# First keys of layer 0: high parts of both row tiles first, and SyncE's context loads asked for after the input

**Profiler page.** The page is one execution under the profiler, slowest core; times in us unless marked ns, Lnnn a source line. Parts: engine busy times, 40 slices in busy tenths (PEclk is TensorE's granted clock), DMA queues, the critical chain, the costliest instruction groups (busy, mean ns, idle before and its releaser), DMA issues.

```text
span 174.9 us, 3518 instructions; the slowest of 8 cores (174.4 to 174.9 us)
## 1 busy us (share of the span) xinstructions
PE 159.5 (91%) x1090; PEld 139.7 (80%) x1090; DVE 141.3 (81%) x532; ACT 108.1 (62%) x332; POOL 53.6 (31%) x87
## 2 busy tenths in 40 slices
PE   4998969999999999999998999999999999898770
PEld 4987548579999999989998989789999867597650
DVE  1999987966988879999999899879799768678461
ACT  3094495679898966968896988363654553531410
POOL 7903536273843350703526000101311102001400
PEclk9999999999999999999999999999999999999996
DMA  4899999999699998600000000000000000000001
GB/s 96 236 309 293 359 344 175 150 166 294 196 240 320 289 301 280 204 4 0 2 0 4 0 0 6 0 2 0 4 0 0 0 4 0 0 0 4 2 0 60
DMA packets 6342, 18.98 MB, mean 109 GB/s; under 512 B 1772, under 2 KB 3380, under 8 KB 5812
## 3 DMA queue, kind: packets, MB, share of 16 engines
q0 software_dynamic: 2016, 10.75, 24.8%
q1 hardware_dynamic: 4308, 8.01, 15.4%
HBM read 20.59 MB, written 0.26 MB: 119 GB/s over the span
## 4 chain that ended last, share of the span: by engine, by line
PE 52%; DVE 21%; ACT 11%; DMA 7%; issue 4%; POOL 1%; DVEq 0%; ACTq 0%; POOLq 0%
PE ps L793 7%; PE ps L1867 7%; DMA w_q<-in_w_q 7%; PE ps L1882 4%; PE ps L921 4%; PE ps L891 4%; ACT a_p L371 3%; DVE a_q_stats L548 2%; PE ps L876 2%; PE ps L1918 2%; PE ps L823 2%; PE ps L906 2%; DVE a_top L652 2%; ACT a_px L373 2%; PE ps L923 2%
## 5 line engine op out<-in xcount | busy, mean ns | idle before, releaser
L234 POOL TENSOR_TENSOR a_q_rstd<-a_q_var,minus_half 128x8 f32<-128x8 f32 x8 | 13.3, 1658 | 33.9 <-DVE a_q_var L552 33.9
L371 ACT ACTIVATE a_p<-ps,a_top 128x256 f32<-128x256 f32 x32 | 15.4, 481 | 12.1 <-DVE a_top L653 12.0
L891 PE MATMUL ps<-work 128*128 128x256 f32 x64 | 20.0, 395 | 1.1 <-DVE a_kxT L601 1.1
L1253 POOL TENSOR_TENSOR late_rstd<-late_mv,minus_half 128x1 f32<-128x1 f32 x6 | 3.4, 570 | 55.9 <-DVE late_mv L1511 55.9
L58 PE MATMUL ps<-ident 128*128 128x128 f32 x114 | 16.6, 305 | 2.6 <-POOL ident L259 2.6
L921 PE MATMUL ps<-a_pT,work 128*128 128x256 f32 x64 | 17.4, 394 | 1.1 <-ACT a_pxT L385 1.1
L58 PEld LDWEIGHTS ps<-ident 128*128 128x128 f32 x114 | 15.8, 219 | 3.0 <-POOL ident L259 2.6
L793 PE MATMUL ps<-w_q,xs_parts 128*128 128x256 f32 x128 | 17.5, 289 | 0.7 <-DMA w_q<-in_w_q 0.6
L793 PEld LDWEIGHTS ps<-w_q,xs_parts 128*128 128x128 f32 x128 | 15.9, 190 | 1.9 <-DMA w_q<-in_w_q 1.0
L1867 PE MATMUL ps<-w_q,xs_parts 128*128 128x256 f32 x100 | 17.1, 296 | 0.0
L652 DVE TENSOR_REDUCE a_top<-ps 128x1 f32<-128x256 f32 x32 | 13.4, 419 | 3.9 <-PE ps L892 3.2
(11 more groups left out here) (246 smaller groups left out, 412.1 us busy)
## 6 DMA issues: line engine op xcount, KB each, us to landing
w_q<-in_w_q POOLq DMA_DIRECT2D x8, 512.0 KB, 14.3
late_up<-in_up SPq DMA_DIRECT2D x1, 2304.0 KB, 12.5
w_q<-in_up POOLq DMA_DIRECT2D x1, 2304.0 KB, 10.7
a_w_kv<-in_w_kv POOLq DMA_DIRECT2D x4, 512.0 KB, 12.6
a_w_kvx<-in_w_kvx SPq DMA_DIRECT2D x4, 512.0 KB, 9.1
a_w_out<-in_w_out POOLq DMA_DIRECT2D x1, 2048.0 KB, 18.8
late_down<-in_down SPq DMA_DIRECT2D x1, 1152.0 KB, 15.0
late_w_kv<-in_a_wkv SPq DMA_DIRECT2D x1, 512.0 KB, 10.2
```

Source lines behind the costliest of these rows:

```text
L234: nc.gpsimd.tensor_tensor(out, var, minus_half[0:rows, 0:columns], ALU.pow).then_inc(ready, 1)
L371: nc.scalar.activation(p[:, s, t], ps_s[:, t, 0:S], ACT.Exp, bias=top[:, s, t, 0:1], accum_out=total[:, s, t, 0:1])
L891: nc.tensor.matmul(ps_s[:, t, 0:S], qT[:, g % 2, 0, rows], kT[:, g, :], start=True, stop=True)
```

**Timings so far.**

| | before |
|---|---|
| time, median of 3 runs (us) | 177.05 |
| profiled execution, its own time (us) | 176.67 |
| span of its slowest core (us) | 174.9 |
| spans of the 8 cores (us) | 174.4 to 174.9 |
| granted TensorE clock, by core | 0.990 to 0.999 |
| PE busy | 159.5 us (91%) |
| DVE busy | 141.3 us (81%) |
| ACT busy | 108.1 us (62%) |
| POOL busy | 53.6 us (31%) |

**Reference program.**

```python
def _div_clamp_fp8(x, scale):
    y = jnp.clip(x / scale, -448, 448).astype(jnp.bfloat16).astype(jnp.float32)
    return y.astype(jnp.float8_e4m3fn).astype(jnp.float32)

def _fp8_linear_pertensor(x, wq, w_scale, in_scale):
    return jnp.einsum('bsi,oi->bso', _div_clamp_fp8(x, in_scale) * in_scale, wq) * w_scale

ln_out = _ln(hidden_states, ln_w, ln_b)
q  = _ln(_fp8_linear_pertensor(ln_out, wq, ...).reshape(b, s, g, hpg, d), ...)   # 8 groups of 2 heads
k  = _ln(_fp8_linear_pertensor(ln_out, wk, ...).reshape(b, s, g, d), ...)        # 8 groups of 128
qx = _ln(_fp8_linear_pertensor(ln_out, wqx, ...).reshape(b, s, g, hpg, d), ...)
kvx = jnp.einsum('bsi,oi->bso', cond, w_kv_x)                                    # 64 context rows
...
```

**Patch.** The first keys no longer take each row tile to its end in turn. They begin once the high parts of both contraction tiles are there, and multiply them for both row tiles; then they wait for the low parts and add those. The second contraction tile's high part, which VectorE writes, has a semaphore count of its own for that (`first_half_ready`, the former `y_half_ready`). The filling products before the first keys are 7 instead of 13. SyncE waits for the input to have landed before it issues the loads of the context and of the context's key weights. Everything else is as it was.

```diff
--- before.py
+++ after.py
@@ -166,8 +166,8 @@
         "params_in ctx_in w_kx_in w_vx_in w_k0_in w_k1_in w_v0_in w_v1_in w_out_in x_in consts_ready scales_ready "
         "exp_warmed blocks_zeroed")
     w_q_in = [sem(f"a0_w_q{g}_in") for g in range(G)]
-    (x_var_ready, x_rstd_ready, z_ready, zT_done, affine_ready, y_in_ready, y_half_ready, xq_ready, xs_hi_ready,
-     xs_ready) = semaphores("x_var_ready x_rstd_ready z_ready zT_done affine_ready y_in_ready y_half_ready xq_ready xs_hi_ready "
+    (x_var_ready, x_rstd_ready, z_ready, zT_done, affine_ready, y_in_ready, first_half_ready, xq_ready, xs_hi_ready,
+     xs_ready) = semaphores("x_var_ready x_rstd_ready z_ready zT_done affine_ready y_in_ready first_half_ready xq_ready xs_hi_ready "
                             "xs_ready")
     (k_done, k_var_ready, k_rstd_ready, k_shift_ready, k_norm0_ready, k_norm1_ready, kT_done, kT0_ready, kT1_ready, v_done,
      v0_ready, v1_ready) = semaphores("k_done k_var_ready k_rstd_ready k_shift_ready k_norm0_ready k_norm1_ready kT_done "
@@ -207,6 +207,7 @@
     def sync(sp):
         sp.dma_start(x[:], P["x"][0].rearrange("(p t) d -> p t d", p=128)).then_inc(x_in, 16)
         sp.dma_start(params[:], P["params"]).then_inc(params_in, 16)
+        sp.wait_ge(x_in, 16)
         sp.dma_start(ctxT[:].rearrange("p t a s -> p (t a s)"), P["ctxT"]).then_inc(ctx_in, 16)
         context_in(0, w_kx_in)
 
@@ -287,7 +288,7 @@
 
             for kt in range(KT if i else 1):
                 if kt:
-                    act.wait_ge(y_half_ready, 1)
+                    act.wait_ge(first_half_ready, 1)
                 last = nc.scalar.activation(y_in[:, i, kt * S:(kt + 1) * S], ps_zT[kt], ACT.Identity,
                                             scale=in_affine[:, KINDS[i], kt, 0:1], bias=in_affine[:, KINDS[i], kt, 1:2])
             last.then_inc(y_in_ready, 1)
@@ -516,14 +517,14 @@
             dve.wait_ge(zT_done, 1)
             kind, kt = KINDS[0], 1
             nc.vector.tensor_scalar(y_in[:, 0, kt * S:(kt + 1) * S], ps_zT[kt], in_affine[:, kind, kt, 0:1],
-                                    in_affine[:, kind, kt, 1:2], ALU.mult, ALU.add).then_inc(y_half_ready, 1)
-            dve.wait_ge(y_half_ready, 1)
+                                    in_affine[:, kind, kt, 1:2], ALU.mult, ALU.add).then_inc(first_half_ready, 1)
+            dve.wait_ge(first_half_ready, 1)
 
         def first_input_high():
             dve.wait_ge(xq_ready, 1)
             kind, kt = KINDS[0], 1
-            tick(nc.vector.tensor_scalar(xs_hi[:, kind, kt, :], xq[:, 0, kt, :], in_scale[:, kind, kt:kt + 1], None,
-                                         ALU.mult))
+            nc.vector.tensor_scalar(xs_hi[:, kind, kt, :], xq[:, 0, kt, :], in_scale[:, kind, kt:kt + 1], None,
+                                    ALU.mult).then_inc(first_half_ready, 1)
 
         def input_rounded(i):
             dve.wait_ge(y_in_ready, i + 1)
@@ -534,7 +535,7 @@
         def input_low(i):
             dve.wait_ge(xs_hi_ready, i + 1)
             if i == 0:
-                settle()
+                dve.wait_ge(first_half_ready, 2)
             for kt in range(KT):
                 last = nc.vector.scalar_tensor_tensor(
                     out=xs_lo[:, KINDS[i], kt, :], in0=xq[:, i % 2, kt, :], scalar=in_scale[:, KINDS[i], kt:kt + 1],
@@ -824,11 +825,24 @@
                                         w_kvx[:, 1, c, kt], start=kt == 0, stop=kt == KT - 1)
             last.then_inc(vx_done, 1)
 
-        def keys(half):
-            pe.wait_ge((w_k0_in, w_k1_in)[half], 16)
-            pe.wait_ge(xs_ready, KINDS.index(K_IN) + 1)
-            for t in range(TT):
-                linear(ps[:, K_BANKS[half][t]], K_IN, t, w_kv[:, 0, half], k_done)
+        def first_keys():
+            pe.wait_ge(w_k0_in, 16)
+            pe.wait_ge(xs_hi_ready, 1)
+            pe.wait_ge(first_half_ready, 2)
+            for n, part in enumerate((xs_hi, xs_lo)):
+                if n:
+                    pe.wait_ge(xs_ready, 1)
+                for t in range(TT):
+                    for kt in range(KT):
+                        last = nc.tensor.matmul(ps[:, K_BANKS[0][t]], part[:, K_IN, kt, t * 128:(t + 1) * 128],
+                                                w_kv[:, 0, 0, kt], start=kt + n == 0, stop=kt + n == KT)
+                    if n:
+                        last.then_inc(k_done, 1)
+
+        def second_keys():
+            pe.wait_ge(w_k1_in, 16)
+            for t in range(TT):
+                linear(ps[:, K_BANKS[1][t]], K_IN, t, w_kv[:, 0, 1], k_done)
 
         def keys_transposed(half):
             pe.wait_ge(k_norm0_ready, half + 1)
@@ -948,10 +962,10 @@
             last.then_inc(out_done, 1)
 
         rows_transposed()
-        keep_busy(nc, ps[:, 0], ident, 13)
-        keys(0)
+        keep_busy(nc, ps[:, 0], ident, 7)
+        first_keys()
         queries(0)
-        keys(1)
+        second_keys()
         context_keys()
         values(0, 0)
         keys_transposed(0)
```

**Effect.** The edit cost 0.88% of the run time.

The changed kernel takes 178.80 us at the median against 176.88 us for the kernel before; the ratio is 1.0088, 95% interval 1.0070 to 1.0106. Predicted were 176.75 us and a range of 176.0 to 177.4.

What follows compares the result with a forecast made beforehand. Three things were taken to limit in turn, with VectorE busy almost without a gap; TensorE's lead of about 1.0 us counted only where VectorE waits, 0.32 us. So 177.05 - 0.3 = 176.75 us, range 176.0 to 177.4.

Steps and rivals of the forecast that it cites:

- The slower load is no danger: Later context key weights: issued near 4.7 us, landing by about 16.6, before the context keys want them at about 17.3.
- The strongest way to the other side: Context weights, asked for late behind a full queue, land at 18.6 us; context keys start 0.4 us later; time 177.45 us.
- 10.5 and 15.45 forecast: TensorE: first keys start near 10.5 us instead of 11.55; context queries end at 15.45 instead of 16.44.
- VectorE passes on little of this: TensorE gains about 1.0 us, but VectorE's statistics delay the keys' power, ending at 17.55; the chain gains 0.32 us.
- before 13.0 forecast: Query weights: later context loads leave their queue more room, so they are expected before 13.0 us.
- The gain that all this leaves: Whole kernel: later stages, filled with TensorE work, carry the chain's gain to the end, 177.05 - 0.3 = 176.75 us.
- one wait of 0.32 us: VectorE's context statistics, at 20.21 us after waiting 0.32 us for TensorE, can begin at 19.89.

**Why the prediction was wrong.**

The prediction was 176.75 us, a small gain; the kernel measured 178.80 us against 176.88, 0.9% slower (interval 0.7% to 1.1%), outside the range.

**The main cause: the context key weights land too late.** With the new wait on its queue, SyncE asks for them only after the input is there, and on the slowest core of the profiled execution (core 4) they land at 19.5 us, where TensorE wants them at 17.4; it stands idle for 2.18 us. With the change complete but the context keys fed from weights that were already there, the kernel took 176.49 us, 0.5% under the kernel before (0.3% to 0.7%). With SyncE's wait alone in the kernel before, it lost 1.4% (0.9% to 1.9%).

**The step that failed** was this one: "The slower load is no danger": 4.7 us for the issue plus 11.9 us, the longest time to landing before, gave a landing at about 16.6. It was 19.5 on core 4: the issue came 0.9 us later than that, at 5.6, since the issue ahead of it took 1.3 us instead of 0.43, and the landing took 13.9 us, 2.0 us more. The time to landing was carried over as if it belonged to the transfer, but it changes with what else is queued. On the eight cores it had been 10.9 to 12.3 us for the later transfer, and rose to 12.2 to 14.5 us (up to 14.9 when the same kernel was run again, up to 15.7 with SyncE's wait alone). Asked for 3 us later on core 4 (5.6 for 2.6), the weights landed 4.7 us later (19.5 for 14.8). With 2.5 MB of value and query weights held back on the other queue, GpSimd's, they landed at 15.1 us, and took 9.6 to 11.4 us from issue to landing on the eight cores. Between 10 and 16 us GpSimd's queue had moved 1.00 MB beside 0.96 MB of SyncE's in the changed kernel, and 0.03 MB beside 1.09 MB with those weights held back. The Trainium skill, page "DMA: Bandwidth & Descriptors", section "Queues, rings and completion order", says that each DMA engine takes turns between the queues it has work for, a packet at a time; the near equal 0.96 and 1.00 MB between 10 and 16 us agree.

**The strongest way to the other side was the right mechanism at too small a size.** It had the context weights land 2 us later and put this at 0.4 us, from a landing at 18.6 us; its time, 177.45 us, lay just outside the stated range. The landing on the slowest core was 19.5 us, and the context keys started at 19.57 instead of 18.22 on the slowest core before, which is 1.35 us; the span went up by 1.3 us, from 174.9 to 176.2. The prediction read the landing of one core, while the time is that of the worst of eight, and they landed between 17.1 and 19.5 us in one execution. It also left out what such a wait does to the clock.

**The second term, which the prediction did not have: the granted clock.** In 10 of the 20 executions some core has a mean granted clock of 0.974 to 0.986, and these take 178.88 to 181.23 us; the other ten take 177.49 to 178.72 us, at the median 1.0 us over the kernel before. With the context keys fed from weights that were already there, no core was under 0.989 in any of 11 executions, so these lower clocks go with the wait for the context key weights. In the run with SyncE's wait alone the trace shows what stands behind such a mean: after 3.97 us idle the clock goes from 1.00 to 0.50 (1.2 of 2.4 GHz), and the context keys' eight products take 3.68 us instead of 1.94. The Trainium skill, page "TensorE: Matmul & The Clock Gate", section "What's actually happening", has the same two levels, the lower one after idleness; this trace agrees. For the changed kernel the clock was traced in a second profile of the same code: after a wait of 3.03 us its core 6 took 3.31 us for the same products. The length of the wait alone does not decide: the clock fell after 2.09 us in one case and stayed at 1.00 after 2.18 us in another.

**What was right.** The first keys start at 10.28 and the queries end at 15.53, against 10.5 and 15.45 forecast, and the second keys end at 17.39, 0.9 us sooner than on the slowest core before. VectorE passes on little of this, as forecast: GpSimd's power for the keys still ends at 17.4, and VectorE's next step behind the context keys' statistics, the query shift, starts no sooner than 20.55 us. The query weights landed at 10.4 us instead of 14.2 on this core (before 13.0 forecast), which is what SyncE's wait bought. The gain that all this leaves was sized at 0.3 us; with the wait for the context key weights gone it measured 0.5%, or 0.7 us by the medians. The prediction had counted one wait of 0.32 us on one core of one execution; over 11 executions the slowest core's span was 174.6 to 174.8 us, where in 23 of the kernel before on that chip it was 175.2 us or more.

**The regrouped keys are not the cause.** Alone (the high parts of both row tiles first, the shorter filling, but no wait on SyncE's queue) they measured 0.4% slower (0.0% to 0.7%), as TensorE then stood idle for up to 1.95 us ahead of the queries, and some core had a mean granted clock of 0.980 to 0.986 in 6 of 12 executions; with eight filling products in that gap they measured 0.1% slower (-0.1% to 0.2%), and no such core in 11 executions, on another chip. In the whole change the query weights come early and the gap is 0.41 us. That the clock falls in this gap itself was not traced; it is inferred from the means, and from their being gone once it was filled.

**Still open:** why SyncE's queue moves nothing for some 4 us after its issues. On core 4 of the changed kernel it was asked at 3.88 us for the context, and from 4 to 8 us only GpSimd's queue (q0) moved bytes:

```profile
q0 software_dynamic: 190, 0.71, 88.9%
```

On the seven other cores SyncE's queue (q1) moved at most 0.01 MB in that time. In the kernel before, where its loads are asked for from 1.7 us on, it moved 0.38 to 0.57 MB in the same stretch; on core 4:

```profile
q0 software_dynamic: 133, 0.50, 48.3%
q1 hardware_dynamic: 202, 0.40, 39.4%
```

So asking later cost this head start as well. With the value weights held back core 4 showed the same as the changed kernel (0.75 MB, again of GpSimd's queue alone), so they are not what holds it up. No run took the key weights or the first query weights off GpSimd's queue.

**What to carry to other kernels.**

A load's time from issue to landing is no property of the load. Before delaying one, add up what the other queues hold at its new place, and take the landing from the slowest core, not from one. What is bought for one load by holding another back must be checked at the other's own consumer, with its margin: here, on core 4, query weights won 3.8 us, of which 1.2 could be used, and the context weights lost 4.7 us, where they had 3.3 us to spare. A wait of some 2 us on TensorE can be paid a second time at the lower clock. Filling products are worth trying where such a wait may come: in a gap of up to 1.95 us they went with the lower clocks being gone; in a longer one they were not tried.

**What the runs showed of the hardware.**

- A transfer of 512 KB took 9.8, 13.9 or 15.7 us from issue to landing on core 4, issued between 5.3 and 5.6 us, with the other queue's later loads held back, in the changed kernel, and with SyncE's wait alone.
- An issue on SyncE's queue took 0.43 us at 2.2 us, and 0.74 to 1.32 us at 4.2 to 5.6 us while from 4 to 8 us only GpSimd's queue moved bytes (changed kernel, core 4). Why it took longer was not tested.
- The granted clock fell after waits of TensorE of 2.09, 2.23, 2.58, 2.73, 3.03, 3.37 and 3.97 us ahead of the context keys, whose eight products then took 2.46 to 3.68 us; it did not after 1.99, 2.06 and 2.18 us, where they took 1.94 us, nor after 3.10 us ahead of the value products in the run with the value weights held back. In the longest case work began again at 21.34 us, and the clock was back between 27 and 28 us.
- The fall can come after work has begun again: with SyncE's wait alone the wait of 2.09 us on core 1 ended at 19.47 us, with the granted clock at 1.00 from 19 to 20 us and at 0.51 from 20 to 21 us.
